# Attention with grams three slots ahead, inverse products two, between the scores of a slot's two banks

## The chip, the cores and the metric

The kernel runs on one core of one Trainium2 chip. The metric is the device time of one execution in microseconds. The program is a small language model tower in one launch: embeddings, one attention, one mixture of experts.

## The reference, cut to what matters

`x` holds 16 sequences of 256 tokens, the model width is 256, with 16 heads of 16 features. The stage that the change touches computes this:

```python
w = w * rsqrt(sum(square(w), -1) + EPS_NORM)          # one direction per token and head
beta = 2.0 * sigmoid(x @ beta_w)
g = log_sigmoid(x @ g_w + g_b)
C = einsum('bhtd,bhsd->bhts', w, w) * beta[:, :, None, :]
L = where(tri_s, C, 0.0) + eye(T)
Rhs = where(tri_s, einsum('bhtd,bhjd->bhtj', w, k), 0.0)
A = solve_triangular(L, Rhs, lower=True, unit_diagonal=True)
qw = where(tri, einsum('bhid,bhtd->bhit', q, w), 0.0)
S = einsum('bhid,bhjd->bhij', q, k) - einsum('bhit,bhtj->bhij', qw, beta[..., None] * A)
logits = where(tri, S * scale + (G[..., :, None] - G[..., None, :]), -1e30)
o = einsum('bhij,bhjd->bhid', softmax(logits), v)
out = o @ Wo
```

Ahead of it stand the embeddings, a layer norm and the projections, and behind it a shared expert and the best four of eight experts for each token.

## The kernel before, in words

The program has four stages, one after the other: `embed_and_project`, `attend`, `route_and_share`, `experts`. Each engine has its own instruction stream, and semaphores join them. The change touches `attend` alone.

`attend` works through each sequence (a batch) in eight chunks of 32 tokens. One chunk is one slot. `chunk(e)` splits a slot's number e into batch and chunk c. The loop `Fori(0, B // 2)` of every engine holds sixteen slots, that is two batches, and runs eight times. A slot goes through these steps:

- grams (`grams_of`, `gram_kq_of`, L1108, TensorE): products of the chunk's w with its k and q, into half of PSUM bank `pA`. In chunks 0 and 1 the same call also makes the w-with-w products of the batch after next (`gram_w_of`, L1101) into `pO`.
- triangles (`triangles`, L1269 and L1271, VectorE): the grams under their masks, and a transposed w, into `RW`, which has four buffers.
- inverse products (`solved`, L1144, TensorE): the chunk's inverse `Xb` times `RW`, into the other half of `pA`.
- U and Z (`weighed`, L1277 and L1279, VectorE): these products times beta, into `UZ`, which has two buffers.
- hats (`hats` of TensorE, L1153, into `pB`; `hats` of VectorE, L1285 and L1286): the corrected queries `Qh` and the step `Hb` for the keys.
- scores and keys (`scores_and_keys`, L1169 to L1180, TensorE): once for each of two banks, `pS` for the scores of all keys so far and `pK` for the keys moved on by one chunk. The scores of bank b are held back by the moved keys and the exponentials of that bank in the slot before.
- peaks (L1291, VectorE), exponentials (`weigh`, L1446, ScalarE) and moved keys (`move_keys`, L1464, ScalarE), once for each bank.
- the weights of the slot before are transposed (`weights_T`, L1195, TensorE) and copied (L1478, ScalarE). In the second half of a batch there is a second transpose of the same slot; both use one bank, `pT`.
- after chunks 3 and 7 the weights meet the values (`out_of`, L1212), are normalised (VectorE L1296, L1298, GpSimd L1058, VectorE L1303), go through Wo (`through_wo`, L1219) and get the residual (`h2_of`, L1310).

The inverses of the 32 by 32 triangles of the next batch are made beside this, by VectorE and GpSimd. VectorE's share is written by hand into its slots: `lane_eights`, `lane_left`, `lane_right` (reductions, L1333 to L1356) in slots 0 to 4 of a batch, `lane_solve` (pairs of L1323 and L1326) three times in slot 5 and four times in slot 6. In slot 4 one `lane_right` stands ahead of the peaks of bank 1 and the last one behind them. When that last one is done, SP stores the inverses (L923) and loads them back in the layout of `Xb` (L927). `lane_solve` of the next batch waits for that store.

The order is written out by hand in each engine's loop. In slot j, before the change:

- TensorE: scores of bank 0 (j), hats (j+1), grams (j+2), transposes (j-1), scores of bank 1 (j), second transposes (j-1), out or Wo, inverse products (j+2).
- VectorE: U and Z (j+1), peaks of bank 0 (j), Qh and Hb (j+1), triangles (j+2), lane work, peaks of bank 1 (j), more lane work or the transposed output (`by_rows`).
- ScalarE: own keys (j+1), exponentials and moved keys of bank 0 (j), copy of the transposed weights (j-1), exponentials and moved keys of bank 1 (j), second copy (j-1).

The waits are calls of `after(engine, iteration, signal, event)`. On TensorE the inverse products wait for the triangles of their own slot (`rw`), the grams for the triangles of the slot before, the hats for U and Z (`u3`). The first transposes wait for the exponentials of bank 1 and for the copy that last emptied `pT`.

Of the kernel before, what the change touches and what calls it, by code (L numbers as in the profile page):

```python
# [5 lines left out]
P = 128  # L6
# [15 lines left out]
CH = 32  # L22
# [680 lines left out]
def attend(nc, sems, loaded, consts, F_d, tm_d, n_d, x_d, h_d, wo, h2_d):  # L703
# [16 lines left out]
    with ExitStack() as ctx:  # L720
# [28 lines left out]

        RW = sb("RW", [P, 4, NG, 4, CH])  # L750

        UZ = sb("UZ", [P, 2, NG, 2, HH, CH])
        Qh = sb("Qh", [P, 2, NG, HH, CH])
        Hb = sb("Hb", [P, 2, NG, HH, HP])
        KS = sb("KS", [P, 2, NG, T])
# [337 lines left out]
        def _(pe):  # L1093
# [18 lines left out]
            def grams_of(it, e, n=None, a=None):  # L1112

                if e is not None:
                    if e % NCH == 0:
                        after(pe, it, f_in, e // NCH)
                    after(pe, it, rw, e - 1)
                if n is not None:
                    if a == 0:
                        after(pe, it, w1_in, n)  # L1120
                    after(pe, it, copied_w, 2 * n + a - 1)
                    if e is not None and a == 0:
                        after(pe, it, h2, 2 * (n - 2) - 2)
                gate(pe, pe_passed)
                for g in range(NG):
                    if e is not None:
                        last = gram_kq_of(e, g)
                    if n is not None:
                        last_w = gram_w_of(n, a, g)
                if e is not None:  # L1130
                    last.then_inc(gram_kq.sem, 1)
                if n is not None:
                    last_w.then_inc(gram_w.sem, 1)

            def solved(it, e):

                n, c, a, q = chunk(e)
                if c == 0:
                    after(pe, it, x_in, n)
                after(pe, it, rw, e)  # L1140
                gate(pe, pe_passed)
                for g in range(NG):
                    for i in range(2):
                        last = mm(vps[pair(i), g, :].rearrange("p (b t) -> p b t", b=4), Xb[pair(i), n % 2, q, g, a, :, :], RW[pair(i), e % 4, g, :, 0:DH], start=True, stop=True)  # L1144
                last.then_inc(v_p.sem, 1)

            def hats(it, e):
# [2 lines left out]
                gate(pe, pe_passed)  # L1150
                for g in range(NG):
                    for h in range(HG):
                        last = mm(hps[r4(h), g, h % 2], RW[r4(h), e % 4, g, 2 + h % 2, :], UZ[r4(h), e % 2, g, :, h % 2, :], start=True, stop=True)  # L1153
                last.then_inc(hat_p.sem, 1)

            def scores_and_keys(it, e, b):
# [15 lines left out]
                for g in (2 * b, 2 * b + 1):  # L1172
                    for i in range(2):
                        own = RW[pair(i), e % 4, g, 0:2, DH:CH]
                        mm(pS[pair(1 - i), b, g % 2, w - CH:w].rearrange("p (b t) -> p b t", b=2), UZ[pair(i), e % 2, g, 0, :, :], own, start=False, stop=False)
                        if carry:
                            last = mm(pK[pair(i), b, g % 2, w - CH:w].rearrange("p (b t) -> p b t", b=2), UZ[pair(i), e % 2, g, 1, :, :], own, start=False, stop=(g % 2 == 1))
                if carry:
                    last.then_inc(keys[b].sem, 1)
                mm(pS[:, b, :, w - CH:w], identb[:], future[:], start=False, stop=True).then_inc(score[b].sem, 1)  # L1180
# [40 lines left out]

            for i in range(4):
                grams_of(0, None, i // 2, i % 2)
            grams_of(0, 0)
            grams_of(0, 1)
            pe.wait_ge(cleared.sem, NCLEAR + cleared.first)
            pe.wait_ge(ready.sem, ready.first + NREADY)
            after(pe, 0, rw, 1)
            solved(0, 0)
            hats(0, 0)  # L1230
            solved(0, 1)
# [2 lines left out]
            with pe.Fori(0, B // 2) as it:  # L1234
                for j in range(SL):
                    n, c, _, _ = chunk(j)
                    scores_and_keys(it, j, 0)
                    hats(it, j + 1)
                    if c < 2:
                        grams_of(it, j + 2, n + 2, c)  # L1240
                    else:
                        grams_of(it, j + 2)
                    weights_T(it, j - 1, 0)
                    scores_and_keys(it, j, 1)
                    if (j - 1) % NCH >= 4:
                        weights_T(it, j - 1, 1)
# [5 lines left out]
                        through_wo(it, 2 * n - 1)  # L1252
                    elif c == 6:
                        through_wo(it, 2 * n)
                    solved(it, j + 2)
            last = B * NCH - 1
            weights_T(0, last, 0)
            weights_T(0, last, 1)
# [5 lines left out]
        def _(dve):  # L1264
# [8 lines left out]
            def weighed(it, e):  # L1273

                after(dve, it, v_p, e)
                nbeta = RW[:, e % 4, :, 2:4, DH + 2:DH + 3]
                dve.tensor_tensor(UZ[:, e % 2, :, 0, :, :], vps[:, :, 0:CH].unsqueeze(2).broadcast_to([P, NG, HH, CH]),  # L1277
                                  nbeta.broadcast_to([P, NG, HH, CH]), ALU.mult)
                dve.tensor_tensor(UZ[:, e % 2, :, 1, :, 0:DH], vps[:, :, CH:64].rearrange("p g (h f) -> p g h f", h=HH),  # L1279
                                  nbeta.broadcast_to([P, NG, HH, DH]), ALU.mult).then_inc(u3.sem, 1)  # L1280

            def hats(it, e):
# [95 lines left out]
                right_products(dve, 0, 0, half)  # L1378
            for part in range(3):
                lane_right(0, 0, part)  # L1380
            triangles(0, 0)
            triangles(0, 1)
            for u in range(6, -1, -1):
                lane_solve(0, 1, u)
            lane_eights(0, 1, False)
            weighed(0, 0)
            hats(0, 0)
            with dve.Fori(0, B // 2) as it:
                for j in range(SL):
                    n, c, _, _ = chunk(j)  # L1390
                    weighed(it, j + 1)
                    peaks(it, j, 0)
                    hats(it, j + 1)
                    triangles(it, j + 2)
                    if c == 0:
                        lane_eights(it, n + 1, True)
                    elif c == 1:
# [809 lines left out]
```

## Time and profile before

| | us |
|---|---|
| median of 3 runs | 2894.53 |
| lowest and highest of them | 2890.65, 2911.34 |
| the profiled execution | 2911.45 |
| its span, first to last instruction | 2909.7 |

The profile is of one execution. Its rows give a start in us from the span's start, a duration, the engine (PE is TensorE, PEld its weight loads, DVE VectorE, ACT ScalarE, POOL GpSimd, SPq the queue of SyncE), the line, the operation, the tile written and the tiles read, and in brackets how long the engine sat idle before the row and what ended that. "issue" there means that the profile shows nothing that the engine waited for.

### The profile page before, as it was taken

To read this page: it belongs to the slowest core of one execution; us is meant where nothing else is said; L and a number is where in the kernel's file an instruction comes from. 1 tells how busy PE (TensorE), PEld (TensorE's weight loads), DVE (VectorE), ACT (ScalarE), POOL (GpSimd) and SP (SyncE) were. 2 spreads that over 40 slices of the span, in tenths; PEclk is the share of its full clock that TensorE was granted. 3 is DMA by queue.
4 is the path that set the end of the run, shared out by engine and by line. 5 is a ranking of instruction groups with operands and counts; after the bars stand their busy time and mean duration, and the time that the engine had idled before them with its cause. 6 is when DMAs were issued, how large, how long until landed. Compare 5 with 4: busy or idle time off the path is not lost. (4 is left out here: it accounts for less than half of the span.)

```text
span 2909.7 us, 83473 instructions
## 1 busy us (share of the span) xinstructions
PE 2549.0 (88%) x28894; PEld 2016.6 (69%) x28895; DVE 1372.2 (47%) x3807; ACT 887.7 (31%) x2092; POOL 1181.2 (41%) x1210
## 2 busy tenths in 40 slices
PE   5887764988888888889699997999999999999996
PEld 3555544777767777767578885777777777777774
DVE  3676566766666657665445553222222222222221
ACT  2555431434334334443322331222222222222221
POOL 4455442534444445344234443333333333333332
PEclk8999875988888889897799998999999999999998
DMA  2334337545354545454533331122111111111113
GB/s 49 115 120 130 90 95 136 108 97 117 83 107 101 109 94 113 93 122 83 125 110 96 111 116 53 33 32 32 32 32 32 32 32 32 32 32 32 32 32 81
DMA packets 435403, 225.95 MB, mean 78 GB/s; under 512 B 284955, under 2 KB 417520, under 8 KB 433090
## 3 DMA queue, kind: packets, MB, share of 16 engines
q1 hardware_dynamic: 399618, 180.35, 24.9%
q0 software_dynamic: 35584, 42.43, 9.4%
q8 instruction: 186, 3.05, 0.4%
q14 instruction: 15, 0.12, 0.0%
HBM read 138.94 MB, written 87.95 MB: 78 GB/s over the span
## 5 line engine op out<-in xcount | busy, mean ns | idle before, releaser
L2021 PE MATMUL pD<-W,hT 114*128 x1620 | 374.3, 381 | 6.4 <-DVE hT L2077 6.4
L2021 PEld LDWEIGHTS pD<-W,hT 114*128 114x128 f32 x1620 | 309.5, 191 | 68.1 <-issue 6.7
L2004 PE MATMUL pH<-W,xT 128*128 x1080 | 333.6, 451 | 1.3 <-ACT xT L2104 1.3
L2004 PE MATMUL pV<-W,xT 128*128 x1080 | 332.1, 450 | 0.0
L1446 ACT ACTIVATE Ps<-pS,nm 128x224 f32<-128x224 f32 (+7 forms) x512 | 166.6, 377 | 411.6 <-DVE nm L1291 411.6
L2109 ACT ACTIVATE sl<-pH 128x682 f32<-128x682 f32 x135 | 99.8, 739 | 616.5 <-PE pH L2004 616.5
L2004 PEld LDWEIGHTS pH<-W,xT 128*128 128x128 f32 x1080 | 205.5, 190 | 88.5 <-issue 3.3
L1169 PE MATMUL pS<-KS,Qh 64*64 64x32 f32 (+7 forms) x2048 | 216.7, 322 | 42.4 <-issue 42.0
L2004 PEld LDWEIGHTS pV<-W,xT 128*128 128x128 f32 x1080 | 194.7, 190 | 78.3
L1973 POOL DMA_INDIRECT sum_scratch<-y,sidx x135 | 214.9, 1592 | 70.7 <-issue 70.7
L2077 DVE COPY hT<-pT 114x256 f32<-114x256 f32 x135 | 57.3, 425 | 342.6 <-PE pT L2013 342.6
L2072 DVE TENSOR_TENSOR g<-sl,pV 128x682 f32<-128x682 f32 x135 | 116.9, 866 | 201.6 <-PE pV L2004 201.6
L1169 PEld LDWEIGHTS pS<-KS,Qh 64*64 64x64 f32 x2048 | 135.6, 149 | 79.6 <-issue 75.7
L1964 POOL TENSOR_TENSOR step<-zero 128x1 f32<-128x1 f32 x137 | 26.4, 193 | 389.3 <-DMA sum_scratch<-y,sidx 375.3
L1291 DVE TENSOR_REDUCE nm<-pS 128x2 f32<-128x64 f32 (+7 forms) x256 | 115.7, 452 | 127.3 <-PE pS L1180 125.7
L1686 PE MATMUL pU<-xT,W12s 128*114 128x256 f32 x768 | 171.8, 384 | 0.0
L245 POOL DMA_INDIRECT E<-in_emb,idx x152 | 145.9, 960 | 53.7 <-issue 53.5
L1965 POOL DMA_INDIRECT xs<-xn_scratch,gidx x137 | 136.1, 993 | 69.9 <-issue 68.9
L1171 PE MATMUL pK<-KS,Hb 64*64 64x128 f32 (+6 forms) x1792 | 162.2, 301 | 0.2 <-issue 0.2
L1195 PE MATMUL pT<-ident,Ps 128*128 128x128 f32 (+3 forms) x776 | 145.4, 318 | 14.4 <-issue 12.6
L1686 PEld LDWEIGHTS pU<-xT,W12s 128*114 128x114 f32 x768 | 137.4, 181 | 28.2
L1108 PE MATMUL pA<-Fs,Wb 64*64 64x64 f32 x2080 | 123.1, 246 | 32.0 <-DVE RW L1271 19.8
(274 smaller groups left out, 5217.5 us busy)
## 6 DMA issues: line engine op xcount, KB each, us to landing
heads_scratch<-FT SPq DMA_DIRECT2D x16, 1536.0 KB, 5.1
Fs<-heads_scratch SPq DMA_DIRECT2D x36, 512.0 KB, 5.4
W<-in_w SPq DMA_DIRECT2D x16, 684.0 KB
Fw<-heads_scratch SPq DMA_DIRECT2D x19, 512.0 KB
xt_scratch<-NPs SPq DMA_DIRECT2D x72, 128.0 KB
lane_M<-xt_scratch SPq DMA_DIRECT2D x18, 512.0 KB, 5.4
Qb<-heads_scratch SPq DMA_DIRECT2D x72, 128.0 KB, 4.9
Wb<-heads_scratch SPq DMA_DIRECT2D x72, 128.0 KB, 4.5
```

The lines of the kernel that those rows point to most:

```text
L245: pool.indirect_dma_start(out=E[:, a, EO[i]:EO[i] + EW[i]], out_offset=None, in_=emb[i], in_offset=bass.IndirectOffsetOnAxis(ap=idx[:, a, ...
L1108: last = mm(gkq[pair(i), g, :].rearrange("p (b m t) -> p b m t", b=2, m=2), Wb[pair(i), n % 2, g, a, q, :, :], Fs[pair(i), n % 2, g, a, :, ...
L1169: mm(pS[pair(1 - i), b, g % 2, 0:w], Qh[pair(i), e % 2, g, :, :], KS[pair(i), e % 2, g, 0:w], start=(g % 2 == 0), stop=False)
L1171: mm(pK[pair(i), b, g % 2, 0:w], Hb[pair(i), e % 2, g, :, :], KS[pair(i), e % 2, g, 0:w], start=(g % 2 == 0), stop=False)
L1195: last = pe.transpose(pT[0:w, g, :], Ps[:, e % 2, g, P * second:P * second + w], ident3[:])
L1446: last = act.activation(Ps[:, e % 2, g, 0:CH * (c + 1)], pS[:, b, g % 2, 0:CH * (c + 1)], ACT.Exp, bias=nm[:, e % 2, g:g + 1])
L1686: last = mm(pU[0:HT, t % 4, m, :], W12s[:, c, m, t * HT:(t + 1) * HT], xT[:, c, :], start=(c == 0), stop=(c == KC - 1))
L1965: pool.indirect_dma_start(out=xs[:], out_offset=None, in_=xn_d, in_offset=bass.IndirectOffsetOnAxis(ap=gidx[:], axis=0)).then_inc(gathered ...
L1973: pool.indirect_dma_start(out=acc_d, out_offset=bass.IndirectOffsetOnAxis(ap=sidx[:], axis=0), in_=y[:], in_offset=None, compute_op=ALU.ad ...
L2004: last = mm(bank[:, i, 0:HH], xT[:, c, :], W12[:, DS(e, 1), c, m, i * HH:(i + 1) * HH].rearrange("p o n -> p (o n)"), start=(c == 0), stop ...
L2021: last = mm(pD[:, 0:D], hT[:, t, :], W3[:, DS(e, 1), t, :].rearrange("p o n -> p (o n)"), start=(t == 0), stop=(t == NHT - 1))
L2072: dve.tensor_tensor(g[:, 0:HF].rearrange("p (i n) -> p i n", i=2), sl[:], pV[:, :, 0:HH], ALU.mult).then_inc(hidden.sem, 1)
```

## The change

Grams and triangles run three slots ahead in place of two. U and Z run two slots ahead in place of one, the inverse products still two. The new order in slot j:

- TensorE: scores of bank 0 (j), grams (j+3), hats (j+1), transposes (j-1), inverse products (j+2), scores of bank 1 (j), second transposes (j-1), out or Wo.
- VectorE: peaks of bank 0 (j), triangles (j+3), Qh and Hb (j+1), U and Z (j+2), lane work, peaks of bank 1 (j), and the rest as before.

`UZ` gets four buffers. The grams and the inverse products share the bank `pA`, so two waits come with the order: the grams of slot e wait for U and Z of slot e-2, and the inverse products of slot e wait for the triangles of slot e+1.

```diff
-        UZ = sb("UZ", [P, 2, NG, 2, HH, CH])
+        UZ = sb("UZ", [P, 4, NG, 2, HH, CH])
...
                     after(pe, it, rw, e - 1)
+                    if e > 2:
+                        after(pe, it, u3, e - 2)
...
-                after(pe, it, rw, e)
+                after(pe, it, rw, max(e + 1, 2))
...
             for i in range(4):
                 grams_of(0, None, i // 2, i % 2)
-            grams_of(0, 0)
-            grams_of(0, 1)
+            for e in range(3):
+                grams_of(0, e)
             pe.wait_ge(cleared.sem, NCLEAR + cleared.first)
             pe.wait_ge(ready.sem, ready.first + NREADY)
-            after(pe, 0, rw, 1)
             solved(0, 0)
...
                     scores_and_keys(it, j, 0)
+                    if c < 2:
+                        grams_of(it, j + 3, n + 2, c)
+                    else:
+                        grams_of(it, j + 3)
                     hats(it, j + 1)
-                    if c < 2:
-                        grams_of(it, j + 2, n + 2, c)
-                    else:
-                        grams_of(it, j + 2)
                     weights_T(it, j - 1, 0)
+                    solved(it, j + 2)
                     scores_and_keys(it, j, 1)
...
                     elif c == 6:
                         through_wo(it, 2 * n)
-                    solved(it, j + 2)
...
-            triangles(0, 0)
-            triangles(0, 1)
+            for e in range(3):
+                triangles(0, e)
...
             weighed(0, 0)
             hats(0, 0)
+            weighed(0, 1)
             with dve.Fori(0, B // 2) as it:
                 for j in range(SL):
                     n, c, _, _ = chunk(j)
-                    weighed(it, j + 1)
                     peaks(it, j, 0)
+                    triangles(it, j + 3)
                     hats(it, j + 1)
-                    triangles(it, j + 2)
+                    weighed(it, j + 2)
```

In the rest of the diff `e % 2` becomes `e % 4` wherever `UZ` is written or read.

## Rows read from the trace of the kernel before

**Rows 1.** The page: TensorE's busy time, share of the span, instructions.

```profile
PE 2549.0 (88%) x28894; PEld 2016.6 (69%) x28895; DVE 1372.2 (47%) x3807; ACT 887.7 (31%) x2092; POOL 1181.2 (41%) x1210
```

**Rows 2.** Busy view of the attention: stretch, length, engines' busy us (instructions), PEclk, DMA, GB/s.

```profile
489.00:1417.00 928.00, 810.14 (x20506) 682.59 (x20506) 600.08 (x1510) 371.62 (x1076) 418.26 (x221) 0.86 0.48 101
```

**Rows 3.** View of waits, TensorE, attention: who waited for what, us, times, longest.

```profile
PE pS L1169 <- issue: 42.0, 21, 4.5
PE pB L1153 <- DVE UZ L1279: 26.2, 47, 1.4
PE pS L1175 <- issue: 14.4, 8, 3.0
```

**Rows 4.** Timeline, TensorE, slots 5 to 7 of one iteration.

```profile
884.70 0.34 PE L1169 MATMUL pS<-KS,Qh 64*64 64x192 f32 x1
...
886.93 0.65 PE L1153 MATMUL pB<-UZ,RW 32*32 32x64 f32 x32 [0.89 <-DVE UZ L1279]
887.50 0.68 PE L1108 MATMUL pA<-Fs,Wb 64*64 64x64 f32 x16
888.12 0.66 PE L1195 MATMUL pT<-ident,Ps 128*128 128x128 f32 x4
...
888.70 0.37 PE L1169 MATMUL pS<-KS,Qh 64*64 64x192 f32 x1
...
891.63 0.37 PE L1169 MATMUL pS<-KS,Qh 64*64 64x224 f32 x1
...
897.40 0.51 PE L1144 MATMUL pA<-RW,Xb 64*64 64x64 f32 x10
...
897.74 0.40 PE L1169 MATMUL pS<-KS,Qh 64*64 64x256 f32 x1
...
900.65 0.66 PE L1195 MATMUL pT<-ident,Ps 128*128 128x128 f32 x4
```

**Rows 5.** Timeline, VectorE, slots 4 to 6 of the same iteration.

```profile
883.55 1.18 DVE L1356 TENSOR_REDUCE lane_X<-lane_prod_A 128x64 f32<-128x1024 f32 x1
...
885.04 1.21 DVE L1356 TENSOR_REDUCE lane_X<-lane_prod_A 128x64 f32<-128x1024 f32 x1
886.17 0.41 DVE L1277 TENSOR_TENSOR UZ<-pA,RW 128x256 f32<-128x256 f32 x1
...
888.58 0.43 DVE L1271 STREAM_TRANSPOSE RW<-Wb 128x256 f32<-128x256 f32 x1
...
895.07 0.40 DVE L1303 STREAM_TRANSPOSE OT<-T 128x256 f32<-128x256 f32 x1
...
898.17 0.62 DVE L1291 TENSOR_REDUCE nm<-pS 128x2 f32<-128x448 f32 x1
```

**Rows 6.** Timeline, ScalarE, slot 7 of the same iteration.

```profile
898.82 0.79 ACT L1446 ACTIVATE Ps<-pS,nm 128x224 f32<-128x224 f32 x2 [3.28 <-DVE nm L1291]
...
899.92 0.58 ACT L1478 ACTIVATE PT<-pT 64x512 f32<-64x512 f32 x1
```

**Rows 7.** Timeline of SP's queue, and the DMA view (KB each, us to landing), 886 to 895.

```profile
886.49 0.35 SPq L923 DMA_DIRECT2D bx_scratch<-lane_X  x1
889.28 2.58 SPq L927 DMA_DIRECT2D Xb<-bx_scratch  x4
...
Xb<-bx_scratch SPq DMA_DIRECT2D x4, 128.0 KB, 2.5
```

**Rows 8.** Timeline, TensorE: idle times with no releaser, and slot 15's first scores.

```profile
905.44 0.19 PE L1169 MATMUL pS<-KS,Qh 64*64 64x32 f32 x1 [1.63 <-issue]
...
951.73 0.40 PE L1169 MATMUL pS<-KS,Qh 64*64 64x256 f32 x1
...
955.88 0.66 PE L1195 MATMUL pT<-ident,Ps 128*128 128x128 f32 x4 [1.37 <-issue]
```

**Rows 9.** Busy view of slot 8 in two iterations, columns as in rows 2.

```profile
903.34:914.46 11.12, 9.49 (x210) 8.29 (x207) 3.87 (x11) 4.25 (x13) 4.96 (x3) 0.60 0.36 72
1132.60:1142.12 9.52, 6.54 (x210) 5.54 (x207) 3.87 (x11) 4.16 (x13) 5.18 (x3) 0.95 0.43 86
```

More of the change, by code:

```diff
@@ L1152, in hats @@
                     for h in range(HG):
-                        last = mm(hps[r4(h), g, h % 2], RW[r4(h), e % 4, g, 2 + h % 2, :], UZ[r4(h), e % 2, g, :, h % 2, :], start=True, stop=True)
+                        last = mm(hps[r4(h), g, h % 2], RW[r4(h), e % 4, g, 2 + h % 2, :], UZ[r4(h), e % 4, g, :, h % 2, :], start=True, stop=True)
                 last.then_inc(hat_p.sem, 1)
@@ L1174, in scores_and_keys @@
                         own = RW[pair(i), e % 4, g, 0:2, DH:CH]
-                        mm(pS[pair(1 - i), b, g % 2, w - CH:w].rearrange("p (b t) -> p b t", b=2), UZ[pair(i), e % 2, g, 0, :, :], own, start=False, stop=False)
+                        mm(pS[pair(1 - i), b, g % 2, w - CH:w].rearrange("p (b t) -> p b t", b=2), UZ[pair(i), e % 4, g, 0, :, :], own, start=False, stop=False)
                         if carry:
-                            last = mm(pK[pair(i), b, g % 2, w - CH:w].rearrange("p (b t) -> p b t", b=2), UZ[pair(i), e % 2, g, 1, :, :], own, start=False, stop=(g % 2 == 1))
+                            last = mm(pK[pair(i), b, g % 2, w - CH:w].rearrange("p (b t) -> p b t", b=2), UZ[pair(i), e % 4, g, 1, :, :], own, start=False, stop=(g % 2 == 1))
                 if carry:
@@ L1276, in weighed @@
                 nbeta = RW[:, e % 4, :, 2:4, DH + 2:DH + 3]
-                dve.tensor_tensor(UZ[:, e % 2, :, 0, :, :], vps[:, :, 0:CH].unsqueeze(2).broadcast_to([P, NG, HH, CH]),
+                dve.tensor_tensor(UZ[:, e % 4, :, 0, :, :], vps[:, :, 0:CH].unsqueeze(2).broadcast_to([P, NG, HH, CH]),
                                   nbeta.broadcast_to([P, NG, HH, CH]), ALU.mult)
-                dve.tensor_tensor(UZ[:, e % 2, :, 1, :, 0:DH], vps[:, :, CH:64].rearrange("p g (h f) -> p g h f", h=HH),
+                dve.tensor_tensor(UZ[:, e % 4, :, 1, :, 0:DH], vps[:, :, CH:64].rearrange("p g (h f) -> p g h f", h=HH),
                                   nbeta.broadcast_to([P, NG, HH, DH]), ALU.mult).then_inc(u3.sem, 1)
```

## The prediction

> **What bounds the kernel now.** I read the page first: TensorE is busy for 88% of the span [rows 1], so the question is what TensorE does in the attention, which is the only stage that the change touches. The busy view gives that stage 928 us, from 489 to 1417 us: TensorE busy 810, VectorE 600, ScalarE 372, and a mean granted clock of 0.86 of full speed [rows 2]. The view of waits then says what TensorE's missing 118 us are [rows 3]: 26.2 us in 47 waits of the hats (L1153) for U and Z from VectorE, and nearly all of the rest ends in "issue", with nothing that the profile shows as the releaser. These idle times are not spread. They come at the head of each loop iteration and at the same few places inside it, for example 1.63 us in the first scores of slot 8 and 1.37 us ahead of the weights' transposes of slot 15 [rows 8]. Nothing that the kernel computes ends them.
>
> I count a slot from the first score of its bank 0. Slot c of a batch is chunk c, eight of them per batch and sixteen batches, and a loop iteration holds two batches. The worked example is the first batch of the fourth iteration, whose slots 5 to 8 start at 884.70, 891.63, 897.74 [rows 4] and 903.34 [rows 9], so slots 5, 6 and 7 take 6.93, 6.11 and 5.60 us. The timeline of TensorE shows each step starting as the one before it ends: hats 886.93, grams 887.50, transposes 888.12, scores of bank 1 888.70. That prices them at 0.57, 0.62 and 0.58 us, and the inverse products (L1144) of 897.40 cost 0.34 us before the scores behind them can start. A slot is therefore TensorE's list of work plus the waits in it. Slot 5 has a wait of 0.89 us for U and Z [rows 4], the longest kind. Read by position over all rows of L1153 with that releaser, 16 of the 47 lie in slot 5 (about 14.8 us), 16 in slot 2 (7.3), 8 in slot 7 (2.4) and 7 in slot 4 (1.8).
>
> Why slot 5 waits is in VectorE's rows [rows 5]: the lane reduction at 885.04 takes until 886.17 before U can start, because it was released at the end of slot 4. So VectorE is nearly as full as TensorE in slots 4 to 7. From start to start its pieces cost: U and Z 0.53, one peaks 0.4 to 0.6, Qh and Hb 0.6, the triangles 0.7 (their transpose starts at 888.58 and ends at 889.01), a lane reduction 1.1, and in slot 6 the features' transpose with the four lane solves behind it 3.10 (895.07 to 898.17). Slot 6 comes to 6.0 us of VectorE in 6.1 us.
>
> **What is removed.** No instruction goes, and none is added in the loop. The wait of the hats goes, since U and Z of slot j+1 are now made in slot j-1. That is 26.2 us in all, and 47 pipeline refills of about 0.07 us (steps that don't wait overlap by that much), 29.5 us at most. This is the ceiling of the gain, 1.0% of the kernel. About 1% is also what a measurement of this kernel can tell from no change.
>
> **What is added.** Three things.
>
> First, the inverse products now stand ahead of the scores of bank 1 and wait for the triangles of slot j+3, which VectorE makes after the peaks of bank 0. TensorE reaches them 0.62 + 0.57 + 0.58 = 1.77 us after the scores. VectorE needs some 0.05 to see the scores, 0.4 to 0.6 for the peaks, 0.34 + 0.43 for the triangles and 0.05 to be seen: 1.3 to 1.5 us. With VectorE free at that moment this wait costs nothing, with 0.3 to 0.5 us to spare. Everything behind it on TensorE (scores of bank 1, second transposes, out, Wo) waits with it when VectorE comes late.
>
> Second, U and Z (slot j+2) now stand in VectorE's queue behind Qh and ahead of the lane work, and wait for inverse products of the same slot, ready 2.5 us after the scores of bank 0. Before, VectorE had its next work at hand there. In slot 4 it makes the lane reduction of 883.55 start at 4.2 us of the slot, peaks of bank 1 at 5.3 and the second reduction at 5.7. Without waits TensorE's slot is some 4.3 long, so in slot 5 that reduction runs from 1.4 to 2.6 where it ran from 0.34 to 1.55. Peaks of bank 0 then run 2.5 to 3.0, the triangles end at 3.75, and the inverse products, which TensorE reaches at 1.27 + 1.77 = 3.05, start at 3.8: a new wait of 0.75 in place of the old one of 0.96 (its 0.89 and the refill). Slot 5 gains 0.2 us, not 1.
>
> Third, the inverse of the next batch must be back from DRAM by slot 6. It leaves after the second lane reduction. Now that ends at 886.25, the store is issued at 886.49, the loads go out from 889.28 to 891.86 and land 2.5 us behind their issue [rows 7], the last at about 893.9, 7.6 us behind the reduction. The inverse products of slot 6 start at 5.8 us of the slot today and would be reached at 3.16. The load lands at 2.6 + 7.6 = 10.2 of slot 5, which is 3.46 of slot 6: a wait of 0.3 us. In second batches slot 5 is 0.5 longer and nothing is left of it.
>
> **Slot 6 and 7, where it is paid.** In slot 6 VectorE takes the peaks of bank 0 at 1.5 as now, triangles and Qh to 3.35, then stands still until the inverse products end at 4.1, and then has U and Z 0.53, the features' transpose and the solves 3.10. Peaks of bank 1 start at 7.65 and not at 6.54 (898.17) [rows 5]: 1.1 us later, and 1.9 to 2.0 us into slot 7 at their end. ScalarE follows at once: exponentials from 898.82, moved keys, second copy from 899.92 to 900.50, 1.7 us in all [rows 6]. That last copy frees the bank for the transposes of slot 7. Today it ends at 2.76 us of the slot and the transposes start at 900.65, or 2.91 [rows 4]: they are just not late. With the change the copy ends at 3.7 and the transposes start at 3.76. TensorE, without the old hats' wait, would be there at 2.54. Slot 7 gets 3.76 - 2.91 = 0.85 us longer in every first batch. In second batches the same place holds the 1.37 us hole that ends at 4.15 of the slot (955.88 against 951.73) [rows 8], and the new wait lies inside it.
>
> **Parts with small prices.** Slot 2 loses its 0.45 us wait, but the features' transpose that Wo needs now comes behind U and Z (4.05 to 4.45 of the slot), and TensorE is at Wo at 3.9: the gain is given back, 0 (from -0.4, the whole wait, to +0.3). In slot 4 the 1.8 us and the refills go, less 0.1 us where the transposes meet later exponentials. Slots 0 and 1 run mostly at the half clock with VectorE idle, so both new waits are covered there; if the clock were full, the covering grams would be half as long and still longer than the triangles. Slot 3 had no wait worth counting. Four buffers of U and Z in place of two cost one longer memset ahead of the loop. The prologue gets one more grams and triangles in a row: 1 us, from 0 to 2. The store, the loads and SP's queue keep their order.
>
> **The sum.** Slot 2: 0. Slot 4: -2.0. Slot 5: 16 x -0.2 = -3.2. Slot 6: 8 x 0.3 = +2.4. Slot 7: 8 x 0.85 = +6.8. Prologue +1.0. Together +5.0 us on the profiled execution's 2911.45 us. That execution is 17 us above the median of the three runs, 2894.53; on the median the sum gives 2899.5 us.
>
> **Rivals.** A: the waits go and nothing comes in their place, because VectorE's queue drains better than my start-to-start sums say. For it: the 0.3 to 0.5 us of slack in light slots. Against: slots 4 and 6, where VectorE's list (4.9 and 6.0 us) is at or above TensorE's. Time 2894.5 - 29.5 = 2865.
>
> B, slower: the lateness of VectorE's peaks of bank 1 in slot 6 is paid in both batches and is followed by a longer stretch of half clock in slot 0. It decides if ScalarE's second copy ends beyond 4.1 us of slot 7. The price: 16 x 0.85 = 13.6 for slot 7, 16 x 0.65 = 10.4 for slot 6 if the load lands 0.35 later still, and for the clock 16 x 0.7 = 11. That last is an estimate from slot 8: it takes 9.52 us at a mean clock of 0.95 and 11.12 us at 0.60 [rows 9], 1.6 us for some 8 us more at the half clock (1.2 GHz), so that 3.5 us more cost 0.7. With -2.0 for slot 4, 0 for slot 5 and +1.0 this is +34, or 2928.5 us.
>
> C: the holes that end in "issue" take up what comes before them. The new wait of slot 7 stands some 2 us before the 1.63 us hole of slot 8 [rows 8], and if the hole is a latency that already runs, the 6.8 us vanish: -1.8, or 2892.7 us. Against it: the hole is there in all eight iterations whatever slot 7 did. The Trainium skill, in "Runtime: NRT & Kernel Launch", section "Instruction fetch mechanics", says that a sequencer fetches its next 16 KiB block while it executes the current one, and that a taken branch breaks this. The trace agrees with the second half: the longest idle time of all, 4.5 us, is one of those at the loop's head [rows 3]. By the first half a wait ahead of a hole would be free, and the sum would be that of C.
>
> **Chances.** The sum 0.45, C 0.22, B 0.18, A 0.15. A reaches a gain above 1% (below 2865.6) in about half of its cases, B a loss above 1% (over 2923.5) in most. Faster 0.07, within 1% 0.77, slower 0.16. The range leaves out the far half of A and most of B beyond its middle: 2868 to 2930.
>
> **What would show it.** The 26.2 us of L1153 behind U and Z should be gone. New rows: L1144 waiting for the triangles in slot 5 (about 0.7 us), VectorE's U waiting for L1144 in nearly every slot, L1195 waiting in slot 7 of first batches for ScalarE, L1144 of slot 6 for the DMA of the inverses (0.3). Slots 5, 6 and 7 of first batches should take 6.7, 6.4 and 6.45 us. It is wrong if slot 5 drops to 6.0, if slot 7 stays at 5.6, or if the holes move.

## The result, and the profile after

| | us |
|---|---|
| kernel before, median of 7 runs | 2903.59 |
| lowest and highest | 2890.65, 2922.69 |
| changed kernel, median of 7 runs | 2874.83 |
| lowest and highest | 2867.33, 2880.97 |
| its profiled execution, span | 2875.85, 2874.1 |

The ratio is 0.9891, with a 95% interval of [0.9856, 0.9926]. The change makes the kernel 1.1% faster, some 29 us. The forecast was 2899.5 us and "within 1%": a small loss, and the time lies on the other side. Executions more than 1.5% above the fastest of the same kernel are left out of every ratio and mean.

All of it is in the attention, from the first score of slot 0 to the first score of slot 127. That stretch took 928 us in the profiled execution before, and here 878. Below are the busy view of the page and of that stretch, columns as in [rows 1, 2].

```profile
PE 2506.1 (87%) x28910; PEld 1978.1 (69%) x28911; DVE 1364.7 (47%) x3811; ACT 876.0 (30%) x2092; POOL 1186.0 (41%) x1210
...
499.00:1376.70 877.70, 758.11 (x20506) 639.02 (x20504) 588.50 (x1508) 359.44 (x1076) 420.47 (x220) 0.93 0.51 107
```

The same 20506 matmul records keep TensorE busy for 758 us, where it was 810 [rows 2]. No work went. PEclk rose from 0.86 to 0.93. The stretch starts 10 us later than before. Kernels whose prologue is that of the kernel before also start late (499, 499 and 506 us in three of them), so the changed prologue is not needed for it.

The view of waits, TensorE, in the attention after the change:

```profile
PE pA L1146 <- DMA Xb<-bx_scratch: 28.1, 16, 3.0
PE pS L1171 <- ACT KS L1459: 17.8, 6, 3.2
PE pT L1197 <- ACT PT L1480: 14.6, 16, 1.2
...
PE pA L1108 <- issue: 9.9, 13, 1.3
PE pA L1146 <- DVE RW L1272: 9.6, 15, 0.8
PE pO L1221 <- DVE OT L1304: 6.4, 16, 0.4
...
PE pS L1171 <- issue: 5.1, 7, 2.8
```

The hats' 26.2 us [rows 3] are gone without rest. In their place stand four kinds of waits of 59 us in all, for the inverses' DMA (28.1), the copy out of `pT` (14.6), the triangles (9.6) and the transposed output (6.4). The 17.8 us for `KS` are another thing: six waits at the loop's head, in the place of the scores' idle time in "issue" [rows 3], under another name. Idle time that ends in "issue" fell from 90 to 42 us. TensorE's whole idle time, the sum of all lines of this view, is therefore nearly the same: 116 us before, 119 after. "Idle" means this sum from here on.

The timeline of slots 5 to 7 of one iteration (starts 865.9, 872.77, 882.77 and, of slot 8, 888.39), all engines:

```profile
868.61 0.35 SPq L923 DMA_DIRECT2D bx_scratch<-lane_X  x1
...
872.98 0.17 DVE L1324 TENSOR_TENSOR lane_prod_A<-lane_X,lane_M 128x4 f32<-128x4 f32 x1 [1.93 <-DMA bx_scratch<-lane_X]
873.11 3.07 SPq L927 DMA_DIRECT2D Xb<-bx_scratch  x4
...
876.43 0.63 PE L1197 MATMUL pT<-ident,Ps 128*128 128x128 f32 x4 [1.15 <-ACT PT L1480]
878.44 0.80 PE L1146 MATMUL pA<-RW,Xb 64*64 64x64 f32 x10 [1.38 <-DMA Xb<-bx_scratch]
...
885.73 0.63 PE L1197 MATMUL pT<-ident,Ps 128*128 128x128 f32 x4 [0.35 <-ACT PT L1480]
```

The store leaves at 868.61, 2.7 us into slot 5, as the working had it. Its landing takes 4.4 us, to 873.0, and not 2.8 as before (886.49 to 889.28 in [rows 7]). The loads are issued until 876.2, and the inverse products start at 878.44. That is 9.8 us behind the store, where 7.4 were reckoned. The store is slower in first batches alone: 3.2 to 4.7 us in all eight, where all seventeen stores before took 2.6 to 3.0; in second batches it still takes 2.6 to 2.7, but the loads behind it are late. Over the whole kernel the median landing of the loads is 2.9 us (longest 4.4), against 2.5 (3.1) before. VectorE stands too, 1.93 us, since its solve of the next batch may not overwrite what the store still reads.

Where the time came from is seen slot by slot. Means over the eight iterations, in us, from the same two traces; "half" is time at 1.2 GHz, summed from the records whose mean is PEclk, and "idle" is the part of TensorE's idle time that falls into the slot.

| slot | 0 | 1 | 3 | 5 | 6 | 7 | 8 | 9 | 14 | 15 |
|---|---|---|---|---|---|---|---|---|---|---|
| length before | 10.44 | 9.45 | 5.82 | 7.16 | 6.11 | 5.60 | 10.45 | 8.05 | 6.57 | 12.67 |
| length after | 10.74 | 7.09 | 4.18 | 6.92 | 9.19 | 5.96 | 5.99 | 8.78 | 9.11 | 8.67 |
| half before | 10.30 | 5.22 | 1.41 | 0 | 0 | 0 | 6.03 | 2.51 | 0 | 4.23 |
| half after | 9.49 | 0.19 | 0 | 0 | 1.71 | 0 | 0 | 1.28 | 2.10 | 0.17 |
| idle before | 0.70 | 0.15 | 1.01 | 1.10 | 0 | 0.30 | 2.01 | 0.02 | 0.35 | 5.62 |
| idle after | 1.39 | 0 | 0 | 0.64 | 2.28 | 0.70 | 0.21 | 0.84 | 2.02 | 3.32 |

Slots 6 and 14 pay 3.1 and 2.5 us each. Slots 1, 3, 8 and 15 give back 2.4, 1.6, 4.5 and 4.0: the very slots that lose their half clock, three of them (3, 8 and 15) with much of their idle time. In slot 1 part of this is this trace of the kernel before: two more of its executions (below) have 2.0 and 1.8 us at half clock there, and 8.1 and 7.9 us of length. The busy view of slots 7, 8, 15 and 0, after:

```profile
882.77:888.39 5.62, 5.27 (x107) 4.04 (x106) 4.34 (x12) 3.09 (x8) 3.56 (x3) 1.00 0.96 151
888.39:894.19 5.80, 5.80 (x203) 5.09 (x202) 3.76 (x10) 3.06 (x9) 2.96 (x2) 1.00 0.48 109
935.58:943.98 8.40, 5.41 (x107) 4.15 (x107) 5.11 (x11) 4.72 (x12) 5.82 (x5) 0.98 0.74 140
943.98:954.12 10.14, 8.46 (x203) 7.49 (x203) 2.55 (x8) 1.77 (x5) 0.65 (x1) 0.66 0.04 8
```

Slot 8 takes 5.80 us without a gap at full clock; in the same place it took 11.12 at 0.60 and, in another iteration, 9.52 at 0.95 [rows 9]. Slot 0 stays as it was.

### The profile page after: what moved, and what is told of

It reads as the page before. It is cut to its first block and busy times, and to the rows that moved or that the text cites. A ratio compares the mean times of both kernels' runs of the same rounds, so it can differ in the third digit from the quotient of the medians.

```text
span 2874.1 us, 83565 instructions
## 1 busy us (share of the span) xinstructions
PE 2506.1 (87%) x28910; PEld 1978.1 (69%) x28911; DVE 1364.7 (47%) x3811; ACT 876.0 (30%) x2092; POOL 1186.0 (41%) x1210
## 5 line engine op out<-in xcount | busy, mean ns | idle before, releaser
L1171 PE MATMUL pS<-KS,Qh 64*64 64x32 f32 (+7 forms) x2048 | 208.4, 310 | 22.9 <-ACT KS L1459 17.8
L1171 PEld LDWEIGHTS pS<-KS,Qh 64*64 64x64 f32 x2048 | 128.0, 139 | 53.8 <-issue 47.2
L1197 PE MATMUL pT<-ident,Ps 128*128 128x128 f32 (+3 forms) x776 | 132.6, 297 | 19.9 <-ACT PT L1480 19.3
L2085 DVE TENSOR_SCALAR y<-pD,wcol 128x256 f32<-128x256 f32 x135 | 65.3, 484 | 166.8 <-PE pD L2023 166.8
```

The source lines that it names most:

```text
L1171: mm(pS[pair(1 - i), b, g % 2, 0:w], Qh[pair(i), e % 2, g, :, :], KS[pair(i), e % 2, g, 0:w], start=(g % 2 == 0), stop=False)
L1197: last = pe.transpose(pT[0:w, g, :], Ps[:, e % 2, g, P * second:P * second + w], ident3[:])
```

## The experiments

Two explanations were open after this. One: the waits of slots 6 and 14 let something run ahead that is idle time elsewhere (rival C's mechanism), and the gain is idle time. Two: the gain is TensorE's clock. Ratios are against the kernel before, run on the same chip.

**A wait in slot 6 alone.** TensorE waits ahead of the scores of bank 1 of slots 6 and 14 for VectorE's solve of the next batch, nothing else.

```diff
                     weights_T(it, j - 1, 0)
+                    if c == 6:
+                        after(pe, it, l_solved, 7 * (n + 2) + 5)
+                        gate(pe, pe_passed)
                     scores_and_keys(it, j, 1)
```

> The kernel before, and one wait more: in slots 6 and 14 TensorE waits, ahead of the scores of bank 1, until VectorE has done the last lane solve but one, about 1.9 us of new idle time in 16 slots, 30 us in all if it is paid. Theory 1 (a wait in slot 6 lets what stands behind the idle times named issue run ahead): these idle times in slots 7/15, 8 and at the loop's head shrink by 20 us or more, the mean granted clock of the attention rises from 0.86 to 0.9 or more, and the time is at or below that of the kernel before (ratio 0.985 to 1.00). Theory 2 (the idle times lie where they lie because of where instructions fall in the stream): nothing of it, ratio 1.007 to 1.012.

Measured: 1.0096 [1.0058, 1.0134], slower. View of waits, TensorE:

```profile
PE pS L1169 <- DVE lane_X L1329: 36.7, 16, 2.7
PE pS L1169 <- issue: 28.3, 10, 4.2
PE pB L1153 <- DVE UZ L1282: 24.8, 52, 1.4
```

Slots 6 and 14 grow by 59 us, and 48 come back in other slots (slot 15 falls from 12.67 to 10.59, slot 8 from 10.45 to 7.79), of which some is clock: 205 us at the half clock against 260. Idle time in "issue" fell from 90 to 83 us only, where theory 1 wanted 20 or more, and the ratio is that of theory 2. So a wait is partly absorbed, but it does not pay for itself. It is not the source of the gain.

**The instruction stream shifted.** 128 increments of a semaphore ahead of the loop move where TensorE's code falls, in the kernel before and in the changed one.

```diff
             grams_of(0, 1)
+            for _ in range(128):
+                gate(pe, pe_passed)
```

> The kernel before with 128 semaphore increments more in TensorE's stream ahead of the loop, where TensorE waits for VectorE anyway. No order, no wait changes; only where the loop's instructions lie in the stream. Theory 1: idle times named issue stay at the same slots and sizes, ratio 0.997 to 1.003. Theory 2: they move to other slots and the time changes by more than 0.4%, either way; part of what the change brought could then be such a shift.

> The changed kernel with 128 semaphore increments more in TensorE's stream ahead of the loop. If the gain is an accident of where instructions fall in the stream, it is gone or halved: ratio 0.995 to 1.003, and half clock back to 200 us or more. If it belongs to the order, ratio 0.985 to 0.993, though the idle times named issue move to other slots as they did in the shifted kernel before.

Measured: 1.0027 [0.999, 1.0063] and 0.9887 [0.9835, 0.9939]. The gain is no accident of where the code lies. But the holes did not stay where they were, as theory 1 had it. In the profiled execution of the shifted kernel before (its slowest of ten), slots 5 and 6 have 1.4 and 0.9 us of "issue" each time, where three traces of the kernel before have none, and idle time is 140 us. In the shifted changed kernel slot 3 has 1.5, where two traces of the changed kernel have 0 and 0.1. So the place of these holes hangs on where the instructions lie in TensorE's stream. The two rows of slots 5 and 6 in the view of waits of the shifted kernel before, which that of the kernel before doesn't have at this size:

```profile
PE pO L1212 <- issue: 11.1, 8, 1.6
PE pA L1108 <- issue: 7.1, 8, 1.0
```

**The changed kernel without its wait for the inverses.** In slots 6 and 14 the inverse products go back to the slot's end, and U and Z behind the peaks of bank 1.

```diff
-                    solved(it, j + 2)
+                    if c != 6:
+                        solved(it, j + 2)
...
                         through_wo(it, 2 * n)
+                        solved(it, j + 2)
...
-                    weighed(it, j + 2)
+                    if c != 6:
+                        weighed(it, j + 2)
...
+                    elif c == 6:
+                        weighed(it, j + 2)
```

> The changed kernel, but in slots 6 and 14 the inverse products stand at the end of the slot again, and U and Z behind the peaks of bank 1. It takes away the wait for the DMA of the inverses (31.1 us in 17 waits) and most of the growth of slot 6 from 6.1 to 9.2 us. Theory 1: slots 6 and 14 fall to 6.1 to 6.6 us, but idle times named issue and the half clock come back in slots 7, 15, 8 and 0, so that the time is the changed kernel's or longer (2870 to 2900, ratio to the kernel before 0.985 to 1.0). Theory 2: the waits of slot 6 are simply paid, and without them the time falls by 25 to 45 us (2830 to 2850, ratio 0.975 to 0.982).

Measured: 0.9808 [0.9741, 0.9874], median 2867.28. View of waits, TensorE:

```profile
PE pS L1171 <- issue: 34.2, 13, 4.5
PE pS L1177 <- issue: 14.2, 11, 3.0
...
PE pT L1197 <- ACT PT L1485: 5.3, 5, 1.3
PE pA L1146 <- DMA Xb<-bx_scratch: 2.2, 4, 0.9
```

The 28.1 us for the DMA became 2.2, and idle time in "issue" rose from 42 to 88 us. Slots 6 and 14 are 42 us shorter in sum, the others 39 longer. In this trace the wait is absorbed. But it is of the slowest of four executions (2879.45 us; two took 2855 and 2858), and the ratio lies where theory 2 had it, by which the waits are simply paid (0.975 to 0.982). It is 0.8% below that of the change, and the two intervals overlap. The runs together do not show that this wait is free.

**The parts.** Grams and triangles three ahead in the kernel before, alone; the change with grams and triangles two ahead; the change with VectorE's U and Z behind the lane work; the order of before with every step one slot further (inverse products at the slot's end, three ahead, caught up in slots 5 to 7). Cores of the edits, in this order, the first against the kernel before and the others against the changed one:

```diff
-                        grams_of(it, j + 2)
+                        grams_of(it, j + 3)
...
-                        grams_of(it, j + 3)
+                        grams_of(it, j + 2)
-                    triangles(it, j + 3)
+                    triangles(it, j + 2)
...
-                    weighed(it, j + 2)
                     if c == 0:
...
+                    weighed(it, j + 2)
                     peaks(it, j, 1)
...
-                    solved(it, j + 2)
+                    elif c != 5:
+                        solved(it, j + 3)
...
-                    weighed(it, j + 1)
+                    elif c != 6:
+                        weighed(it, j + 2)
```

> The kernel before with grams and triangles three slots ahead alone; inverse products stay at the end of the slot and U and Z one slot ahead. TensorE still waits for U and Z, now ahead of the grams (about 26 us in all). Theory 1: slot 6 keeps 6.1 us, nothing runs ahead, ratio 0.996 to 1.004. Theory 2 or an effect of the grams' place on TensorE: slots 8 and 15 get shorter as they did with the change (from 10.4 and 12.7 us), ratio 0.985 to 0.993.

> The changed kernel with grams and triangles two slots ahead as before; the rest of the change stays (inverse products between the scores, U and Z two ahead). The inverse products then wait for the triangles of their own slot, made at the same place. If the third slot of lead matters, the ratio is 0.995 or more. If, as the run with grams alone says, it doesn't, the ratio is 0.985 to 0.992 and the slots have the lengths of the changed kernel.

> The changed kernel with U and Z (slot j+2) behind the lane work in VectorE's order, ahead of the peaks of bank 1. It takes away what VectorE waits for the inverse products (112.6 us in 129 waits) and brings the inverses of the next batch to DRAM and back about 1 us earlier. Theory A (TensorE's idle time is shared between named waits and those named issue, and one takes up the other, so only the clock moves the time): the wait for the DMA in slot 6 falls, slot 6 falls by 1 to 2 us, other slots grow by nearly as much, ratio to the kernel before 0.980 to 0.992 as for the changed kernel. Theory B (waits are paid in full): 15 to 30 us less than the changed kernel, ratio 0.975 to 0.983.

> The order of the kernel before, with grams, triangles, inverse products and U and Z all one slot further ahead: inverse products (three ahead) stay at the end of the slot, U and Z (two ahead) at VectorE's head of it, and slots 5 to 7 are left out and caught up, so that the inverses' DMA isn't waited for. The hats' 26 us of waits go (but slot 7's 2.4), and no wait comes between the scores of the two banks. Theory A: idle time of TensorE stays near 120 us, clock as before, ratio 0.992 to 1.002: it is the place of the inverse products that brings the clock. Theory C (the removed waits of the hats are what brings the gain, by themselves and by the clock): ratio 0.980 to 0.990, half clock down from 260 us to 150 or less.

| edit | ratio | attention us | half us | idle us |
|---|---|---|---|---|
| grams three ahead, alone | 1.0003 [0.9974, 1.0033] | 934 | 281 | 113 |
| change, grams two ahead | 0.983 [0.9781, 0.9879] | 862 | 108 | 107 |
| change, U and Z behind the lane work | 0.9862 [0.9811, 0.9913] | 867 | 135 | 103 |
| order of before, one further | 0.9898 [0.9863, 0.9933] | 875 | 183 | 109 |

The third gram ahead is not needed, and in the changed kernel it may cost: with grams two ahead the inverses' store lands after 2.6 to 2.9 us again, and the wait for the DMA is 10.6 us and not 28.1 (the first line below, from that kernel's view of waits). The two ratios' intervals overlap. All kernels of this section up to here that gain have U and Z two slots ahead, in either order: with the inverse products between the scores or at the slot's end. No run moves the inverse products forward and leaves U and Z one slot ahead, so the two are not told apart. The last kernel has no wait on the DMA at all, and its gain is as large, but not of the same kind: its half clock is 183 us and not the 150 or less that theory C wanted, and one trace of the kernel before has 184 too. The other lines are from its view of waits, TensorE:

```profile
PE pA L1146 <- DMA Xb<-bx_scratch: 10.6, 12, 1.6
...
PE pS L1171 <- issue: 38.7, 8, 5.6
...
PE pA L1108 <- DVE UZ L1289: 7.4, 18, 0.7
...
PE pB L1155 <- DVE UZ L1289: 4.2, 14, 0.3
```

**Both good edits together.** The change, grams two ahead, and U and Z behind the lane work.

> The changed kernel with grams and triangles two slots ahead and U and Z behind the lane work: the two earlier runs in one. Theory D (the attention takes 711 us at full clock, 0.37 us for each us at half clock, and TensorE's idle time of 110 to 120 us, as fitted on ten traces): with half clock of 100 to 130 us, the attention takes 860 to 875 us and the ratio is 0.980 to 0.987, no better than either edit alone. If the two edits added up, the ratio would be 0.973 to 0.979.

Measured: 0.9757 [0.9723, 0.979], median 2836.0, the fastest of all. The expectation that it would be no better than either edit fell. View of waits, TensorE:

```profile
PE pS L1171 <- issue: 30.6, 8, 5.6
...
PE pA L1146 <- DMA Xb<-bx_scratch: 7.0, 10, 1.3
PE pT L1197 <- ACT PT L1480: 3.9, 10, 0.7
```

Named waits are down to 10.9 us, from 77. Here idle time did fall, to 88 us, so absorption has its limits: with fewer waits in sum the holes in "issue" fill up only to 77 us. They held 90 before.

**The clock, by itself.** Four wide matmuls (bf16, 512 columns, from the identity into a bank that is rewritten behind them; nobody reads them) behind the scores of bank 0 in slots 0 and 8, where the half clock is. They are work added and nothing else. As a control the same four stand in slots 6 and 14, where the clock is full, behind a wait for the bank's last reader. Then the first edit again in the changed kernel and in the fastest.

```diff
                     scores_and_keys(it, j, 0)
+                    if c == 0:
+                        for _ in range(4):
+                            mm(pK[:, 1]..., identb[:], identb[:].unsqueeze(1).broadcast_to([P, 4, P]), start=True, stop=True)
```

> The kernel before with four bf16 matmuls of 512 columns more in slots 0 and 8, behind the scores of bank 0, into a bank that is free there; their result isn't used. They cost 0.9 us at full clock and 1.7 us at half clock, 16 times, 14 to 27 us. Theory D with the clock as the carrier: if wide matmuls let the clock come back sooner in slots 0 and 8 (10.3 and 6.0 us at half clock each), these fall by 3 us or more each, 50 us in all, which gives back some 18 us, so the ratio is 0.997 to 1.004. If they do nothing to the clock, half clock stays at 260 us or rises and the ratio is 1.005 to 1.010.

> The kernel before with the same four wide matmuls, but in slots 6 and 14 behind the weights' transposes, where TensorE is at full clock. Clock theory: nothing to win there, the half clock stays at 180 to 260 us, the work is paid or hidden in idle time named issue: ratio 1.000 to 1.006. If the gain of e10 came from a shift of the instruction stream, it appears here too: ratio 0.985 to 0.993.

> The changed kernel with the four wide matmuls in slots 0 and 8. Slot 8 has no half clock left to win back and slot 0 has 9.6 us. Clock theory: half clock falls by 3 to 4 us in slot 0, 28 us in all, worth 10 us, against 14 to 20 us of work: ratio 0.989 to 0.996, no gain over the changed kernel. If the matmuls gained as much as in e10 (1.3%), the ratio would be 0.977 to 0.980 and the gains would be of different kinds.

> The kernel of e9 (grams two ahead, U and Z behind the lane work, ratio 0.976) with the four wide matmuls in slots 0 and 8. Clock theory: slot 0 has 10.0 us at half clock and slot 8 2.5; if slot 0 falls to 6 as it did in e10 and slot 8 to 1, some 5.5 us x 8 x 0.38 = 17 us come back for 14 to 20 us of added work: ratio 0.972 to 0.980. Against it: work is simply added, ratio 0.981 to 0.985.

| kernel | ratio | attention us | half us | idle us |
|---|---|---|---|---|
| before, fillers in slots 0 and 8 | 0.987 [0.9813, 0.9926] | 892 | 125 | 109 |
| before, fillers in slots 6 and 14 | 0.9987 [0.9953, 1.0021] | 922 | 190 | 124 |
| changed, fillers in slots 0 and 8 | 0.9896 [0.986, 0.9931] | 879 | 86 | 118 |
| fastest, fillers in slots 0 and 8 | 0.9797 [0.975, 0.9843] | 844 | 67 | 92 |

The source view of the fillers' line in the first of these:

```profile
L1240 PE MATMUL pK<-identb x64: 379/507/634, 507.4 to 1353.9; 128*128 128x512 bf16 x64
```

Its busy view, slot 8 of one iteration and the whole attention:

```profile
903.02:912.02 9.00, 7.11 (x215) 5.59 (x213) 3.77 (x11) 3.64 (x12) 3.19 (x3) 1.00 0.43 89
...
506.30:1398.60 892.30, 781.17 (x20563) 643.72 (x20563) 597.07 (x1508) 369.12 (x1076) 419.11 (x220) 0.93 0.50 105
```

Sixty-four matmuls of 0.5 us are added, and the kernel is 1.3% faster, more than the clock theory had expected. The ratio rests on three executions (2847, 2878 and 2881 us); the trace is of a fourth and slowest, 2896.10 us, that the ratio leaves out. Even in it TensorE is busy for 781 us with the added matmuls, against 783 to 810 without in three traces of the kernel before. The clock is at 0.93, as in the changed kernel. The same matmuls in slots 6 and 14 give nothing that can be told. So time at the half clock in slots 0, 1, 8 and 15 is time of the kernel, and work that raises the clock can pay for itself. In the changed and the fastest kernel the fillers lower the half clock too (to 86 and 67 us, from 126 and 123), but it is less, and the added work takes it back.

**The two kernels once more.** The granted clock differs between executions of one kernel, so each was profiled again, before twice and changed once. Busy view of the attention, columns as above. Before, second time:

```profile
487.50:1394.40 906.90, 782.65 (x20502) 658.10 (x20503) 599.27 (x1510) 371.11 (x1076) 418.47 (x220) 0.90 0.49 103
```

Before, third time:

```profile
488.90:1410.60 921.70, 805.23 (x20502) 678.57 (x20502) 598.90 (x1509) 371.48 (x1076) 418.36 (x220) 0.87 0.49 102
```

Changed, second time:

```profile
494.20:1380.70 886.50, 752.11 (x20505) 633.56 (x20504) 588.27 (x1508) 358.42 (x1076) 419.74 (x220) 0.94 0.50 106
```

> The kernel before, for a second trace: how far do the attention's length (927.8 us), TensorE's idle time (122 us) and its time at half clock (260 us) differ between two executions? If they differ by less than 10, 10 and 30 us, the differences of 50 and 134 us to the changed kernel are its own.

> The changed kernel, for a second trace: attention 868 to 888 us, half clock 100 to 155 us, idle 117 to 137 us if one trace is enough to speak of them.

> The kernel before, third trace. Attention 900 to 930 us, half clock 180 to 265 us, idle 120 to 130 us. By the fit, attention = 704 + idle + 0.38 x half clock, to 10 us.

Before takes 928, 907 and 922 us in the attention with 260, 184 and 244 at the half clock; changed 878 and 886 with 126 and 115. The profiled pair overstates the gain (50 us). The means differ by 37, and the medians of the whole kernel by 29; the attention of the changed kernel starts 8 us later in the mean. Idle time is 116, 122 and 115 us before and 119 and 134 changed. The expectation that two executions of one kernel differ by less than 10 us of attention and 30 of half clock fell.

**What an us at half clock costs.** A straight line was laid through the fourteen profiled executions without fillers (three of before, two of changed and nine with edits). It goes through attention less TensorE's idle time, against half-clock time, and is 711 + 0.38 x half. The texts put down ahead of the runs have earlier fits of this kind, with idle times some 6 us longer. All but one lie within 9 us of it, the kernel with everything one further 15 below. The four kernels with fillers lie 14 to 25 us above it, which is what their added work costs. By it, the change's means (229 to 120 us of half clock) are worth 41 us, against which idle time went from 118 to 126. That leaves 33 of the 37, and 4 are unexplained.

A fit through different kernels is no proof of cause; the fillers are nearer to one. The mean granted clock is on record for every execution, though, not only for the profiled ones. It gives the half-clock time of the whole program: 2 x (1 - clock) x span. In 62 executions of the unchanged kernel before, on four chips, it goes from 391 to 487 us, and among those of one chip the time grows by 0.38 us for each us of it (correlation 0.88). In the seven of the changed kernel it is 332 to 374 us, less than in any of the 62. The table takes the differences of the means to the kernel before on the same chip (for the changed kernel, to all 62), in us. "Worth" is 0.38 of the half clock, and "rest" is what is left of the time; a few us of either are noise.

| kernel | time | half clock | worth | rest |
|---|---|---|---|---|
| changed | -33 | -78 | -30 | -3 |
| changed, stream shifted | -35 | -101 | -39 | +4 |
| wait in slot 6 alone | +29 | +14 | +5 | +24 |
| changed, without its wait for the inverses | -47 | -65 | -25 | -22 |
| grams three ahead, alone | +5 | +51 | +19 | -15 |
| change, grams two ahead | -48 | -92 | -35 | -13 |
| change, U and Z behind the lane work | -41 | -64 | -24 | -17 |
| order of before, one further | -31 | -19 | -7 | -24 |
| both good edits | -70 | -79 | -30 | -40 |
| before, fillers in slots 0 and 8 | -38 | -125 | -47 | +10 |
| before, fillers in slots 6 and 14 | -1 | -21 | -8 | +7 |

The gain of the change is all clock by this reckoning. That of the order one further is not: 24 of its 31 us are something else. Its trace has 9 us less idle time than the mean of before (109 against 118), and lies 15 below the line; those 15 are unexplained. Grams three ahead, alone, is two terms that cancel. The four kernels that beat the change (its wait for the inverses taken out, each good edit, both) have 24 to 35 us by the clock, and 13 to 40 besides; with both edits idle time is 30 us less than before (88 against 118). That the change pays these away in waits of its own fits its view of waits, and is not shown for each.

The Trainium skill, in "TensorE: Matmul & The Clock Gate", section "HAM oscillation — how this bites in real kernels", reckons the loss as the time at the low clock times a half. By that page's figure, as an estimate, these 109 us would be worth 55. The traces and the runs give 0.38 and not 0.5, so the measurement decides.

## Why the prediction was wrong

The forecast was 2899.5 us, a loss of 5. The kernel gained 29.

**The step that failed** is "Slots 0 and 1 run mostly at the half clock with VectorE idle, so both new waits are covered there". It is right about the waits. But it took the half clock of those slots, and of 8, 9 and 15, as given, and the sum has no term for it. That term is about -30 us over the whole program by all runs, and -41 by the traces of the attention. Rival B did have a price for the clock, but for longer half clock only and at 0.2 us per us, from the lengths of two slots [rows 9]; the runs give 0.38. The busy times in the same two rows give it as well: 9.49 against 6.54 us of TensorE for 7.9 us more at the half clock, 0.37 for each. In length only 1.6 us of them show, since the iteration at full clock has one hole of 1.3 us more in "issue". The two rows were a warning, too: slot 8 at 0.95 against 0.60 in two iterations of one kernel, at the same work. A term that varies so by itself can be moved by an edit.

Without the clock the runs leave -3 us, where the sum had +5. That is near, but by luck: its parts were far off and cancelled, as follows.

**The hats' wait**: right. 26.2 us went.

**The new waits**: named right, sized wrong. For the triangles 0.75 in every slot 5 and 13 was expected; 9.6 us came in 15 waits, 6.0 us of them in the eight slots 13, 2.4 in slot 2 and 1.2 in three of the slots 5. The copy out of `pT` made 14.6 us in 16 waits, not 6.8 in 8: 6.4 in slot 6 (the 1.15 us above is one), 5.6 in slot 7 and 2.7 in slot 15. For the DMA of the inverses +2.4 was reckoned, 0.3 in each of eight first batches. It cost 28.1 in sixteen, 11.9 in first batches and 16.2 in second ones. In first batches the reduction ended when it should; the store's landing and the loads behind it took longer. In second batches the store left 2.65 us into slot 13 in place of 1.7, and the loads behind it took longer. The statement that in second batches "nothing is left of it" is false: it was 2.67 us in slot 14 of this iteration.

**The slots**: 6.7, 6.4 and 6.45 us were forecast for slots 5, 6 and 7 of first batches. Measured: 6.92, 9.19 and 5.96. Slot 5 gave back 0.24 us in the mean, as reckoned (0.2).

**Idle time as a fixed cost**: wrong. The sum added new waits to holes that end in "issue". In the change 59 us of new waits and 17.8 under a new name stand where 26.2 of named and 48 of "issue" went, and the whole idle time went from 116 to 119. This is C's mechanism, with 0.22, and it holds in part: the wait in slot 6 alone cost 0.96%, and the fastest kernel has less idle time in all. The holes move when the stream is shifted. The Trainium skill, in "Runtime: NRT & Kernel Launch", section "Instruction fetch mechanics", has the sequencer fetch its next block while it runs the current one. Waits that shorten holes behind them fit this rule, and so do holes that move with the stream (slots 5 and 6 above); that the holes are fetches is shown by no run here.

**The rivals**: A (2865) comes nearest in time and is wrong in cause, since many waits came in place of the old one. B's waits came and were longer than it priced (24 us for slots 6 and 7; 42.7 for the DMA and the copy), but its clock term had the wrong sign, and so had its time. C had half of the mechanism and not the gain. The time lies inside the range of 2868 to 2930.

**Open**: why the half clock falls away in slots 1, 8 and 15 when U and Z are two ahead. Idle time left slots 8 and 15 in the changed kernel, and that fits. But in the fastest one slot 8 has 2.5 us of half clock again and slot 15 only 1.0, with idle times of 2.3 and 4.4. The amount differs by 76 us between executions of one kernel. No run here sets it by hand other than by adding work. Open too: why the store of first batches lands later in the changed kernel.

## What to carry to other kernels

Where the granted clock is below full in a stage, put a term for it into the sum, at both signs, before counting waits; time at the half clock is the kernel's own time, here 0.38 us for each, and two slots with the same work at two clocks in one trace show that it can move. Idle time with no releaser is not to be added to new waits as if it were fixed: a wait ahead of it may be free in part. And when a step moves ahead, try its distance and its place in the other engine's queue apart from each other: here grams two ahead and U and Z behind the lane work were worth more (2.4%) than the change as made (1.1%).

## What was not expected of the hardware

- 64 matmuls of 0.5 us whose results nobody reads made the kernel 1.3% faster (0.987, from three executions) when they stood in slots at the low clock, and made no difference that can be told in slots at the full clock.
- The granted clock of one and the same kernel, untouched, gave 184, 244 and 260 us at half clock in three executions, and 21 us between the shortest and the longest attention.
- The landing of the inverses' store in first batches went from 2.6 to 3.0 us to 3.2 to 4.7, and the longest load from 3.1 to 4.4, with the same transfers in the same order on the queue of SyncE.
- Among executions of one unchanged kernel, each us less at the half clock came with 0.38 us less time (62 executions, 391 to 487 us at the half clock).
